# Sorted expert tiles of 256 rows: 39 whole ones replaced by 25 whole and 11 of two halves

## The edit

The table of tiles gets 25 tiles with one expert each and 11 tiles of two halves of 128 rows, each half with an expert of its own: an expert's rows fill whole tiles first, capped at 25 in all, and the rest goes into halves. Routing computes two sets of offsets instead of one. In a paired tile the first layer runs per half, on 128 columns, and the hidden layout is by halves; its second addition waits for its first. The load of the last shared rows moves ahead of the wait for all additions.

```diff
-NX = (2 * NTOK + NE * (T - 1)) // T
+NFULL = (2 * NTOK - NE * (T - 1) + T - 1) // T
+NPART = (2 * NTOK - NFULL * T + NE * (P - 1)) // P
+NX = NFULL + -(-NPART // 2)
+NU = NFULL + 2 * (NX - NFULL)
...
 def route_offsets(nc, dve, rt, m, s_step):
...
-    chain(dve, rt, s_step, v.tensor_scalar(rt["n_tiles"], rt["incl"][:, NT - 1, :], 1.0 / T, (T - 1) / (2.0 * T), ALU.mult,
-                                           ALU.add))
-    chain(dve, rt, s_step, v.tensor_scalar(rt["n_tiles"], rt["n_tiles"], MAGIC, -MAGIC, ALU.add, ALU.add))
-    chain(dve, rt, s_step, v.tensor_tensor_scan(rt["ends"], rt["ones32"][:, 0:NE], rt["n_tiles"], 0.0, ALU.mult, ALU.add))
-    chain(dve, rt, s_step, v.tensor_tensor(rt["off"], rt["ends"], rt["n_tiles"], ALU.subtract))
-    chain(dve, rt, s_step, v.scalar_tensor_tensor(rt["pos"], _row(rt["off"]).to_broadcast([P, NT, NE]), float(T), rt["pos"],
-                                                  ALU.mult, ALU.add))
+    step(v.tensor_scalar(full, counts, 1.0 / T, -(T - 1) / (2.0 * T), ALU.mult, ALU.add))
+    rounded(full)
+    step(v.tensor_tensor_scan(ends, rt["ones32"][:, 0:NE], full, 0.0, ALU.mult, ALU.add))
+    step(v.tensor_tensor(rows, ends, full, ALU.subtract))
+    step(v.tensor_scalar(rows, rows, float(NFULL), None, ALU.min))
+    step(v.tensor_scalar(ends, ends, float(NFULL), None, ALU.min))
+    step(v.tensor_tensor(full, ends, rows, ALU.subtract))
+
+    step(v.scalar_tensor_tensor(part, full, -float(T), counts, ALU.mult, ALU.add))
+    step(v.tensor_scalar(part, part, 1.0 / P, (P - 1) / (2.0 * P), ALU.mult, ALU.add))
+    rounded(part)
+    step(v.tensor_tensor_scan(part_ends, rt["ones32"][:, 0:NE], part, 0.0, ALU.mult, ALU.add))
+
+    step(v.tensor_tensor(jump, part_ends, part, ALU.subtract))
+    step(v.tensor_scalar(jump, jump, float(P), float(NFULL * T), ALU.mult, ALU.add))
+    step(v.scalar_tensor_tensor(jump, ends, -float(T), jump, ALU.mult, ALU.add))
+    step(v.tensor_scalar(full, full, float(T), None, ALU.mult))
+    step(v.tensor_scalar(rows, rows, float(T), None, ALU.mult))
+    step(v.tensor_tensor(rt["cand"], rt["pos"], over(full), ALU.is_ge))
+    step(v.tensor_tensor(rt["cand"], rt["cand"], over(jump), ALU.mult))
+    step(v.tensor_tensor(rt["pos"], rt["pos"], over(rows), ALU.add))
+    step(v.tensor_tensor(rt["pos"], rt["pos"], rt["cand"], ALU.add))
...
+        SP = S1 + NFULL
...
+        def hidden(t, n, paired):
+
+            if paired:
+                c, h = 4 * (n % 2), n // 2
+                return t[:, c:c + 4, h * P:(h + 1) * P]
+            return t[:, 2 * n:2 * n + 2, :]
...
             load(S2 + 1, (S2 + 1) % 2, (S2 + 1 - NX) * T)
+            load(S2 + 2, S2 % 2, (S2 + 2 - NX) * T)
             sp.wait_ge(s_add, 32 * NX)
             h_tile(NFIRST)
             h_tile(NFIRST + 1)
...
-            load(S2 + 2, S2 % 2, (S2 + 2 - NX) * T)
...
                 for h in range(2):
+                    if h and i >= SP:
+
+                        pool.wait_ge(s_add, 32 * (i - S1) + 16)
                     pool.indirect_dma_start(m["h_dram"], col(ids, 2 * (i - S1) + h), ysb[i % 2][:, h, :], None,
                                             compute_op=ALU.add).then_inc(s_add, 16)
...
+            def expert(n):
+                return pe.value_load(m["tile_expert"][0:1, bass.ds(n, 1)], min_val=0, max_val=NE * UNIT)
+
+            def full_unit(i):
+                return expert(i - S1)
+
+            def part_units(i):
+                return [expert(2 * i - (2 * SP - NFULL - h)) for h in range(2)]
...
+            def l1_parts(i, r, units):
+
+                wait(pe, s_xl, i + 1)
+                for n in range(4):
+                    wait(pe, s_silu, 4 * i + (n - 3))
+                    u, h = units[n // 2], n // 2
+                    for c in range(4):
+                        for k in range(KC):
+                            w = [f[:, bass.ds(u + (k * HID + (4 * (n % 2) + c) * P), P)] for f in ff]
+                            last = split3(nc.tensor, H[n][:, c * P:(c + 1) * P], w,
+                                          [t[:, k, h * P:(h + 1) * P] for t in xT[r]], k == 0, k == KC - 1)
+                    last.then_inc(s_l1, 1)
...
+            def parts(i, r):
+                l1_parts(i, r, part_units(i))
+                tx_gathered(i + 1, 1 - r)
+                l2(i - 1, 1 - r, part_units(i - 1))
```

More of the change, by code:

```diff
@@ L98, in build @@
         pairs = keep.take(4 * NT, F32).rearrange("p (t k c) -> p t k c", k=2, c=2)
-        tile_expert = keep.take(NX, I32)
+        tile_expert = keep.take(NU, I32)
         iota_e = keep.take(NE, F32)
@@ L1049, in route_memory @@
     rt.update({n: a.take(NT, F32) for n in ("m1", "m2", "i1", "i2", "gap", "egap", "den", "slot1", "slot2", "half", "ones32")})
-    rt.update({n: a.take(NE, F32) for n in ("n_tiles", "ends", "off")})
-    rt["tile_no"], rt["n_past"] = a.take(NX, F32), a.take(NX, F32)
-    rt["past"] = a.take(NX * NE, F32).rearrange("p (t e) -> p t e", e=NE)
+    rt.update({n: a.take(NE, F32) for n in ("n_full", "full_ends", "full_rows", "n_part", "part_ends", "jump")})
+    rt["tile_no"], rt["n_past"] = a.take(NU, F32), a.take(NU, F32)
+    rt["past"] = a.take(NU * NE, F32).rearrange("p (t e) -> p t e", e=NE)
     rt["count"] = 0
@@ L1133, in route_offsets @@
-    chain(dve, rt, s_step, v.scalar_tensor_tensor(rt["pos"], _row(rt["off"]).to_broadcast([P, NT, NE]), float(T), rt["pos"],
-                                                  ALU.mult, ALU.add))
+    step = lambda ins: chain(dve, rt, s_step, ins)
+    rounded = lambda t: step(v.tensor_scalar(t, t, MAGIC, -MAGIC, ALU.add, ALU.add))
+    over = lambda ap: _row(ap).to_broadcast([P, NT, NE])
+    full, ends, rows, part, part_ends, jump = (rt[n] for n in (
+        "n_full", "full_ends", "full_rows", "n_part", "part_ends", "jump"))
@@ new lines, in route_offsets @@
+    counts = rt["incl"][:, NT - 1, :]
+    step(v.tensor_scalar(full, counts, 1.0 / T, -(T - 1) / (2.0 * T), ALU.mult, ALU.add))
[6 more added lines that the diff above has]
+    step(v.scalar_tensor_tensor(part, full, -float(T), counts, ALU.mult, ALU.add))
@@ L1157, in route_table @@
     dve.wait_ge(s_ti, 16)
-    chain(dve, rt, s_step, v.tensor_tensor(rt["past"], rt["tile_no"].rearrange("p (t o) -> p t o", o=1).to_broadcast([P, NX, NE]),
-                                           _row(rt["ends"]).to_broadcast([P, NX, NE]), ALU.is_ge))
+    for lo, hi, ends in ((0, NFULL, rt["full_ends"]), (NFULL, NU, rt["part_ends"])):
+        n = hi - lo
+        last = v.tensor_tensor(rt["past"][:, lo:hi], rt["tile_no"][:, 0:n].rearrange("p (t o) -> p t o", o=1).to_broadcast([P, n, NE]),
+                               _row(ends).to_broadcast([P, n, NE]), ALU.is_ge)
+    chain(dve, rt, s_step, last)
     chain(dve, rt, s_step, v.tensor_reduce(rt["n_past"], rt["past"], AX.X, ALU.add))
@@ L1163, in route_table @@
     chain(dve, rt, s_step, v.tensor_scalar(rt["n_past"], rt["n_past"], float(UNIT), float(UNIT), ALU.mult, ALU.add))
-    v.tensor_copy(m["tile_expert"][:, 0:NX], rt["n_past"]).then_inc(s_table, 1)
+    v.tensor_copy(m["tile_expert"][:, 0:NU], rt["n_past"]).then_inc(s_table, 1)
 def expert_block(nc, m, consts, w_ffn, out):
@@ L1273, in _ @@
             slice_(1)
-            sp.dma_start(rt["tile_no"], consts[:, K_TI:K_TI + NX]).then_inc(s_ti, 16)
+            sp.dma_start(rt["tile_no"], consts[:, K_TI:K_TI + NU]).then_inc(s_ti, 16)
             load(2, 0, 2 * T)
@@ L1354, in silu, with h_hi, step @@
                 A(hs[n % 2], H[n][:, :], ACT.Silu, scale=inv1).then_inc(s_silu, 1)
-            def h_hi(i, r, n):
+            def h_hi(i, r, n, paired):
                 wait(act, s_silu, 4 * i + (n + 1))
                 wait(act, s_l2, i - 1)
-                A(hT[r][0][:, 2 * n:2 * n + 2, :], hs[n % 2].rearrange("p (c t) -> p c t", c=2), ACT.Copy,
+                A(hidden(hT[r][0], n, paired), hs[n % 2].rearrange("p (c t) -> p c t", c=4 if paired else 2), ACT.Copy,
                   scale=S_FH).then_inc(s_hh, 1)
-            def step(i, r):
+            def step(i, r, paired=False):
                 for n in range(4):
                     silu(i, n)
-                    h_hi(i, r, n)
+                    h_hi(i, r, n, paired)
                 if not isinstance(i, int) or i + 1 < n_all:
@@ L1383, in _ @@
             tiles(act, splitting, 4, n_splitting)
-            tiles(act, step, n_splitting, n_all)
+            tiles(act, step, n_splitting, SP)
+            tiles(act, lambda i, r: step(i, r, True), SP, S2)
+            tiles(act, step, S2, n_all)
         @block.vector
@@ L1394, in x_lo, with h_lo @@
                     ALU.subtract).then_inc(s_xl, 1)
-            def h_lo(i, r):
+            def h_lo(i, r, paired):
                 for n in range(4):
                     wait(dve, s_hh, 4 * i + (n + 1))
-                    c = slice(2 * n, 2 * n + 2)
-                    STT(hT[r][1][:, c, :], hs[n % 2].rearrange("p (c t) -> p c t", c=2), S_FH, hT[r][0][:, c, :],
```

(52 more changed lines are left out.)

## The computation

```python
gate_logits = x_flat @ gate_w.T                       # 4096 x 8
top_k_gates, top_k_idx = jax.lax.top_k(gate_logits, 2)
top_k_gates = softmax(top_k_gates, axis=1)
shared   = silu(x_flat @ shared_w1.T) @ shared_w2.T   # 256 -> 1024 -> 256
expert_e = silu(x_flat @ experts_w1[e].T) @ experts_w2[e].T
out = h + shared + sum over the two chosen e of gate_e * expert_e
```

## Where the time went without the edit

| what | value |
|---|---|
| time, median of 3 runs (lowest to highest) | 1360.86 us (1358.52 to 1361.19) |
| the profiled execution's own time | 1355.9 us |
| its span | 1354.2 us |
| TensorE matmul busy, whole span | 1190.0 us (88%) |
| VectorE / ScalarE / GpSimd busy | 816.3 / 683.4 / 528.8 us |
| TensorE busy, granted clock, 860 to 1300 us | 438.51 of 440.00 us, 1.00 |
| the same, 1300 to 1354.2 us | 43.07 of 54.20 us, 0.94 |
| VectorE routing operation on 8 / 256 elements per partition | 0.17 / 0.42 us |
| POOL issue of an indirect addition, mean | 1.61 us |

### One profiled run, no edit

The page is one execution under the profiler, slowest core; times in us unless marked ns, Lnnn a source line. Parts: engine busy times, 40 slices in busy tenths (PEclk is TensorE's granted clock), DMA queues, the critical chain, the costliest instruction groups (busy, mean ns, idle before and its releaser), DMA issues. The chain is left out here.

```text
span 1354.2 us, 29661 instructions
## 1 busy us (share of the span) xinstructions
PE 1190.0 (88%) x10142; PEld 1006.7 (74%) x10143; DVE 816.3 (60%) x1542; ACT 683.4 (50%) x1240; POOL 528.8 (39%) x531
## 2 busy tenths in 40 slices
PE   2688888898888988888875999999999999999997
PEld 1476666776676866666664899899999998999986
DVE  5687778887788777788663865333433333333331
ACT  2465545555545555456433676455544444455551
POOL 0333434333344333443320477224444444454420
PEclk9799988999999889999776999999999999999998
DMA  4121022220122211221103354213323222223324
GB/s 161 40 56 58 15 71 71 72 70 5 65 70 70 70 34 36 70 70 48 48 16 102 126 193 150 81 34 49 48 49 52 49 46 46 46 46 47 57 36 156
DMA packets 61989, 89.00 MB, mean 66 GB/s; under 512 B 8882, under 2 KB 52578, under 8 KB 61874
## 3 DMA queue, kind: packets, MB, share of 16 engines
q1 hardware_dynamic: 44290, 65.64, 15.0%
q0 software_dynamic: 17072, 20.61, 9.4%
q10 hardware_dynamic: 576, 2.09, 0.4%
HBM read 56.41 MB, written 26.88 MB: 62 GB/s over the span
## 5 line engine op out<-in xcount | busy, mean ns | idle before, releaser
L314 PE MATMUL bank<-scratch,ffn_lo 128*128 128x256 f16 x1008 | 277.6, 275 | 0.0
L1354 ACT ACTIVATE scratch<-bank 128x512 f32<-128x512 f32 x220 | 130.9, 595 | 265.0 <-PE bank L314 250.1
L1400 DVE SCALAR_TENSOR_TENSOR scratch<-scratch 128x512 f16<-128x512 f32 x220 | 152.8, 697 | 171.6 <-ACT scratch L1359 171.6
L312 PE MATMUL bank<-scratch,ffn_hi 128*128 128x256 f16 x880 | 241.6, 275 | 7.4 <-DVE scratch L1393 7.4
L312 PE MATMUL bank<-ffn_hi,scratch 128*128 (+1 forms) x880 | 240.7, 274 | 1.7 <-DVE scratch L1408 1.7
L313 PE MATMUL bank<-scratch,ffn_hi 128*128 128x256 f16 x880 | 241.6, 274 | 0.0
L313 PE MATMUL bank<-ffn_lo,scratch 128*128 (+1 forms) x880 | 240.6, 273 | 0.0
L314 PE MATMUL bank<-ffn_hi,scratch 128*128 (+1 forms) x880 | 240.6, 273 | 0.0
L1321 POOL DMA_INDIRECT h_sum<-scratch x78 | 125.9, 1615 | 206.7 <-DVE scratch L1415 194.8
L312 PE MATMUL bank<-scratch 128*128 128x256 f16 (+3 forms) x512 | 150.9, 308 | 28.4 <-PEq L175 23.9
L313 PE MATMUL bank<-scratch 128*128 128x256 f16 (+3 forms) x512 | 152.1, 308 | 0.0
(11 more groups left out here) (210 smaller groups left out, 2587.1 us busy)
## 6 DMA issues: line engine op xcount, KB each, us to landing
scratch<-in_x SPq DMA_DIRECT2D x16, 768.0 KB, 5.9
scratch<-in_w_ffn SPq DMA_DIRECT2D x16, 640.0 KB, 6.1
ffn_lo<-in_w_ffn SPq DMA_DIRECT2D x16, 512.0 KB, 5.1
h_sum<-ffn_lo SPq DMA_DIRECT2D x16, 256.0 KB, 4.2
x_rows<-ffn_lo SPq DMA_DIRECT2D x16, 256.0 KB, 4.4
scratch<-x_rows SPq DMA_DIRECT2D x16, 256.0 KB, 5.2
scratch<-h_sum SPq DMA_DIRECT2D x16, 256.0 KB, 2.9
ffn_hi<-scratch SPq DMA_DIRECT2D x8, 448.0 KB, 6.2
```

The costliest lines, as they stand in the source:

```text
L312: pe.matmul(out, a[0], b[0], start=start, stop=False, skip_group_check=True)
L314: return pe.matmul(out, a[1], b[0], start=False, stop=stop, skip_group_check=True)
L1354: A(hs[n % 2], H[n][:, :], ACT.Silu, scale=inv1).then_inc(s_silu, 1)
L1400: STT(hT[r][1][:, c, :], hs[n % 2].rearrange("p (c t) -> p c t", c=2), S_FH, hT[r][0][:, c, :], ALU.mult, ALU.subtract).then_inc(s_hl, 1)
```

## On the chip

The kernel now needs 0.69% more time.

The changed kernel takes 1367.95 us (median of 12 runs, 1362.14 to 1371.88) against 1358.91 us before (12 runs measured beside it). The ratio is 1.0069, with a 95% interval of 1.0053 to 1.0085: it is slower, by about 9 us or 0.7%, a small loss that is clear of the noise. The profiled execution took 1370.6 us, its span is 1368.9 us.

The account below looks back on a forecast made before the run. TensorE was taken as the limit through the sorted stage, so time follows tile count and price per tile. Gains of 32.8 + 8.9 less 1 and 3.5 gave 37 us: 1360.9 to 1324 us, range 1316 to 1346.

Parts of the forecast that it names:

- The four terms that the sum added up: Whole kernel: 32.8 us for three tiles, 8.9 for the moved load, minus 1 for later additions, minus 3.5 for routing.
- Three tiles fewer, 32.8 us: Sorted stage: three of 55 tiles go, each worth 10.92 us on TensorE, saving 32.8 us.
- The load of the last shared rows ahead of the wait for all additions, 8.9 us less 1 us for additions that end later: Kernel's end: TensorE's 6.7 us wait and slow matmuls go, 8.9 us gained; serial additions may delay shared output 1 us.
- Routing, 3.5 us more: Routing on VectorE: 15 more operations, about 3.5 us, partly on TensorE's path.
- A weight load doesn't hold a 128-column matmul back, ... and a paired tile costs what a full one did: Paired tiles' first layer: 96 matmuls of 128 columns, estimated 55 ns each, replace 48 of 256 at no extra tile cost.
- The row that the step rested on: Profile before: matmuls of 56 columns, each with its own weight load, every 26 ns; those of 256 every 109 ns.
- The strongest way to the other side: Paired tiles: TensorE's sequencer falls behind on added addresses, reads and instructions; 4.5 us more a tile, about 1374 us.

## Afterwards

### Why the prediction was wrong

The forecast was 1324 us, 37 us faster; the kernel became 9 us slower. The four terms that the sum added up held; what failed is a price that it put at nothing, that of a paired tile over a whole one.

**Three tiles fewer, 32.8 us: held.** The whole tiles that remain still follow each other every 10.92 us, at the granted clock of 1.00.

**The load of the last shared rows ahead of the wait for all additions, 8.9 us less 1 us for additions that end later: held.** The last three tiles and the stores take 37.78 us instead of 46.08, 8.3 us less; with the load moved alone, in the kernel before, it was 9.0 us, and the kernel took 1351.38 us against 1360.23 us. The difference of 0.7 us fits the 1 us, but runs of the changed kernel with fixed experts gained about 9 us with the same additions, so that term is not shown. What ends the changed kernel is now the memory traffic, as the chain of waits shows (start us, us, what): the last addition, then a store of 256 KB that lands behind the copy of the early rows, then the load that needed its buffer, then the last output.

```profile
1342.26 3.76 DMA h_sum<-scratch
...
1349.68 12.77 DMA out<-scratch
1362.47 3.05 DMA scratch<-h_sum
1365.54 0.69 DVE scratch L1449
```

**Routing, 3.5 us more (12 operations of 0.17 and 3 of 0.42 us add up to 3.3): held.** The first shared tiles reach their steady pace 4.0 us later. TensorE waits 4.6 us for the first shared output on VectorE, which stands behind the longer routing in VectorE's order; in the kernel before it waited 0.8 us for it:

```profile
PE bank L312 <- DVE scratch L1408: 0.8, 1, 0.8
```

**"A weight load doesn't hold a 128-column matmul back, ... and a paired tile costs what a full one did": this step failed.** The half about the array was right: with constant weight addresses the 96 matmuls of 128 columns, each with a weight load, ran at 56 ns each. On a page's rule it would not have been so: the Trainium skill, "TensorE: Matmul & The Clock Gate", section "Back-to-back issue gap", gives about 81 ns a matmul for a sustained stream of weight loads and matmuls of 128 columns. The changed kernel's 79 ns (237 ns a triple) look like that rule at work, but the 56 ns with constant addresses show that here it is not; the measurement decides.

What failed is the inference from array time to tile time. The paired stage runs at 15.7 us a tile instead of 10.9: the twelve tile steps that the paired tiles touch take 180.7 us instead of 131.0, 49.7 us more, and that turned 37 us of gain into the loss: 32.8 + 8.3 - 4.0 - 49.7 = -12.6 us in the stretches that the change touches, read from one execution of each kernel (the medians differ by 9 us). **The main cause is the computing of weight addresses between the short matmuls on TensorE's instruction stream.** The three f16 matmuls that make one fp32 product, a triple, get their experts' weights through two register additions. The stream needs 237 ns for a triple with these two, in the kernel before as in the changed one. In a full tile that hides behind 3 x 109 = 327 ns of matmuls; in a paired tile only 167 ns are there, and the triple takes 237. With constant addresses in the first layer alone, the kernel took 1326.65 us instead of 1367.95, and 39.1 of the 49.7 us were gone. With the first layer computing only one address per triple, whichever of the two it was, it took 1334.1 and 1334.5 us.

The rest is the four reads of the expert table per tile, about 0.75 us of the stream each, and the second layer's additions, which a stream without slack can no longer hide: with these gone too, a paired tile took 11.05 us and the kernel 1324.53 us. Nothing else in the paired tile (halved layout, serial additions, gathers) had a price: the 0.1 us over a whole tile is the matmuls' own. That the time is the forecast's own number is partly luck, since that kernel's four runs spread from 1318 to 1327 us.

The row that the step rested on could not bear it. Matmuls of 56 columns at 26 ns were twelve in a row with addresses fixed when the program was built; they show what loads and matmuls can do, not what instructions that are computed on the way cost. The strongest way to the other side was named rightly, and priced at 4.5 us a tile; measured are 49.7 / 11 = 4.5 us a paired tile. That the price fits so well is luck, since nothing in the prediction works it out. A slower kernel was given a chance of 0.08. Full tiles show no idle time, but a stage that is limited by its matmuls at 327 ns a triple shows nothing in its waits and busy shares of an instruction stream that needs 237. The trace of the kernel before held that number already, in the starts of its register instructions.

A rival would be that a load whose address stands in a register is itself slower, since every run that took out an addition also made loads constant. The trace speaks against it: the second load of a triple uses the same computed address as the first and starts 15 ns behind it, while the load behind an addition starts only when that has ended (in the triple at 1185.34, 50 ns after the first addition's end). How the remaining loss divides between table reads and the second layer's additions is not shown, as no run took out one without the other.

### What to carry to other kernels

Halving the columns of a matmul halves the array time that hides its instructions, so count what TensorE's stream must do per matmul (address additions, table reads, waits), not only columns and weight loads. An engine that is 100% busy hides the load of its instruction stream: a row from code with fixed addresses says nothing on computed ones. The starts of its register instructions in the trace tell the stream's own pace, and the cheap test is the same kernel with constants in their place. Where an expert's address must be computed, keep matmuls wide, or let one addition serve more of them: with one addition per three matmuls of 128 columns the array's pace was kept, with two it was not.

### What the runs showed of the hardware

- Per three matmuls of 128 columns none or one computed address gives 167 ns, whichever of the two it is, and two give 237 ns. On TensorE's instruction stream each has its price: triples start 124 ns apart with one and 237 ns apart with two, also where the matmuls take 327 ns. What the kernel pays is what goes beyond the matmuls.
- TensorE's stream runs ahead for a while: the first layers of the first two paired tiles began with two to four triples at 0.17 us each before the pace fell to 0.24. With constant addresses in the first layer, the first two paired tiles still took 11.04 us and later ones 11.9 to 12.2, when that lead was used up (the last two 11.7 and 11.3).
- A table read takes about 0.75 us of TensorE's stream, of which its load is 0.3 us. Where two stood ahead of a layer and there was no lead, TensorE sat idle for up to 1.3 us; whole tiles, with one read ahead of a layer, show no idle time that is put down to "issue".
- A 256 KB store took 12.77 us to land behind 3.4 MB of copies, against 2.1 us at the median in the kernel before.
